# A layer-norm deviation by square root and reciprocal, and identity products ahead of the second expert stage

**Profiler page.** The page is one execution under the profiler, slowest core; times in us unless marked ns, Lnnn a source line. Parts: engine busy times, 40 slices in busy tenths (PEclk is TensorE's granted clock), DMA queues, the critical chain, the costliest instruction groups (busy, mean ns, idle before and its releaser), DMA issues.

```text
span 1142.0 us, 25281 instructions
## 1 busy us (share of the span) xinstructions
PE 946.8 (83%) x7694; PEld 771.7 (68%) x7694; DVE 751.6 (66%) x2650; ACT 604.9 (53%) x1630; POOL 622.1 (54%) x578
## 2 busy tenths in 40 slices
PE   1524999957999999989999899999898882999970
PEld 1523999955666676666776667776676651999970
DVE  4682222217999988898778897769879865333327
ACT  1200333325877788667788677877577561333320
POOL 2153444437767686557655379544385452455543
PEclk9996999988999999999999999999999995999995
DMA  7897787741577486100000000000000002677746
GB/s 207 128 99 245 207 211 207 206 102 33 102 124 125 80 142 117 15 10 30 1 2 2 1 20 20 2 2 1 2 33 6 2 20 65 200 210 208 208 139 196
DMA packets 105951, 106.57 MB, mean 93 GB/s; under 512 B 10034, under 2 KB 77748, under 8 KB 105824
## 3 DMA queue, kind: packets, MB, share of 16 engines
q1 hardware_dynamic: 96720, 86.41, 31.9%
q0 software_dynamic: 9104, 18.57, 7.0%
HBM read 65.22 MB, written 40.24 MB: 92 GB/s over the span
## 4 chain that ended last, share of the span: by engine, by line
PE 64%; DVE 19%; issue 6%; DMA 4%; ACT 3%; SPq 1%; POOL 1%; another core or an unknown queue 1%; DVEq 0%; POOLq 0%; ACTq 0%
PE bank L1438 11%; PE bank L1366 11%; PE bank L1376 10%; PE bank L1447 10%; PE bank L1463 9%; PE bank L1470 4%; DVE prob L1256 2%; DVE x_sb L1216 2%; PE bank L1299 2%; PE bank L1301 1%; PE bank L1300 1%; PE bank L1358 1%; DVE x_sb L1134 1%; ACT prob L877 1%; DVE pT L1269 1%
## 5 line engine op out<-in xcount | busy, mean ns | idle before, releaser
L791 POOL TENSOR_TENSOR prob<-prob,rsum 128x256 f32<-128x256 f32 (+3 forms) x256 | 314.8, 1255 | 194.0 <-DVE rsum L1263 193.5
L877 ACT ACTIVATE prob<-prob,negmax 128x384 f32<-128x384 f32 (+3 forms) x512 | 282.2, 553 | 95.6 <-DVE negmax L1256 93.4
L1256 DVE CUSTOM_DVE_ANT_0 prob<-bank,bias_tab 128x384 f32<-128x384 f32 (+3 forms) x512 | 230.8, 484 | 54.2 <-PE bank L1438 51.5
L836 ACT ACTIVATE hT<-bank 128x512 f32<-128x512 f32 x144 | 86.0, 597 | 254.9 <-PE bank L1366 254.9
L1438 PE MATMUL bank<-kst,qst 64*128 64x256 f32 (+2 forms) x1536 | 179.1, 350 | 29.2 <-DVE negmax L1256 14.5
L1447 PE MATMUL bank<-ident,prob 128*128 128x128 f32 x1280 | 186.6, 280 | 2.1 <-ACT pT L884 1.9
L1438 PEld LDWEIGHTS bank<-kst,qst 64*128 64x128 f32 x1536 | 116.9, 187 | 86.0 <-issue 47.4
L1123 DVE COPY yo<-bank 128x128 f32<-128x128 f32 x144 | 42.1, 292 | 193.9 <-PE bank L1376 176.8
L1447 PEld LDWEIGHTS bank<-ident,prob 128*128 128x128 f32 x1280 | 145.0, 142 | 33.9 <-issue 16.9
L1463 PE MATMUL bank<-pT,vst 128*64 128x256 f32 x1280 | 163.4, 389 | 0.8 <-ACT pT L884 0.7
L1366 PE MATMUL bank<-xrT,w1t 128*128 128x128 f32 x1152 | 155.4, 279 | 2.3 <-DMA w1t<-L_ffn_fc_w 2.3
(11 more groups left out here) (217 smaller groups left out, 1161.7 us busy)
## 6 DMA issues: line engine op xcount, KB each, us to landing
w1t<-L_ffn_fc_w SPq DMA_DIRECT2D x144, 256.0 KB
slot_dram<-fill SPq DMA_DIRECT2D x15, 975.0 KB
bias_dram<-hg SPq DMA_DIRECT2D x1, 5120.0 KB, 54.7
xr<-slot_dram SPq DMA_DIRECT2D x72, 65.0 KB
y_dram<-yo SPq DMA_DIRECT2D x72, 64.0 KB, 3.4
bias_tab<-bias_dram SPq DMA_DIRECT2D x1, 4096.0 KB, 13.3
in_tile<-y_dram SPq DMA_DIRECT2D x8, 512.0 KB, 4.6
slot_dram<-fill SPq DMA_DIRECT2D x2, 1040.0 KB
```

The costliest lines, as they stand in the source:

```text
L791: g.tensor_tensor(out=pv, in0=pv, in1=rsum[:, n % 8, hs].unsqueeze(2).to_broadcast([P, 2, (n % QT + 1) * P]), op=ALU.mult).then_inc(norm_d ...
L836: a.activation(hT[:, n % 2, :], bank[2 + n % 2][:], ACT.Gelu).then_inc(gelu_done, 1)
L877: a.activation(prob[n % 8][:, h, :], prob[n % 8][:, h, :], ACT.Exp, scale=-1.0, bias=negmax[:, i % 8:i % 8 + 1], accum_out=lsum[:, n % 8, ...
L1256: v.tensor_tensor_reduce(out=prob[n % 8][:, h, :], in0=BANK_OF["S", b, n, h // 2][h % 2][:, 0:w], in1=bias_tab[:, HG * (n // QT) + h, SEQ ...
```

**Timings so far.**

| what | value |
|---|---|
| device time, median of 3 runs (lowest, highest) | 1149.4 us (1146.57, 1151.03) |
| the profiled execution's own time | 1143.83 us |
| its span in the trace | 1142.0 us |
| mean granted TensorE clock | 0.952 |
| busy: TensorE, VectorE, ScalarE, GpSimd | 946.8 (83%), 751.6 (66%), 604.9 (53%), 622.1 (54%) us |
| chain that ended last, by engine | PE 64%, DVE 19%, issue 6%, DMA 4%, ACT 3% |

**Task.**

```python
def _layernorm(x, axis=-1, eps=1e-05):
    m = jnp.mean(x, axis=axis, keepdims=True)
    v = jnp.var(x, axis=axis, keepdims=True)
    return (x - m) / jnp.sqrt(v + eps)

def _L0_attn_ref(x, Wq, Wkv, Wout, bout, rel_emb):
    B, N, D = x.shape
    q = (x @ Wq).reshape(B, N, h, dh).transpose(0, 2, 1, 3) * scale
    kv = x @ Wkv
    k, v = (kv[..., :dh], kv[..., dh:])
    sim = jnp.einsum('bhid,bjd->bhij', q, k)
    ...
    sim = sim + bias.transpose(2, 0, 1)[None] * bias_scale
    sim = jnp.where(causal[None, None], -jnp.finfo(sim.dtype).max, sim)
    attn = jax.nn.softmax(sim, axis=-1)
    out = jnp.einsum('bhij,bjd->bhid', attn, v)
    ...
    return out @ Wout + bout

def _L0_ffn_ref(x, gate_w, fc_w, proj_w):
    gates = jax.nn.softmax(xt @ gate_w, axis=-1)
    top_v, top_i = jax.lax.top_k(gates, K)
    top_v = top_v / jnp.sum(top_v, axis=-1, keepdims=True)
    h = jnp.einsum('nd,edf->enf', xt, fc_w)
    h = jax.nn.gelu(h, approximate=False)
    eo = jnp.einsum('enf,efd->end', h, proj_w)
    ...

x = L0_attn_x                      # (8, 512, 128)
x = x + 0.5 * _L0_ffn_ref(_layernorm(x), gate_w, fc_w, proj_w)
x = x + _L0_attn_ref(_layernorm(x), Wq, Wkv, Wout, bout, rel_emb)
x = x + 0.5 * _L0_ffn_ref(_layernorm(x), gate_w, fc_w, proj_w)
```

**Patch.** The deviation is computed by one `Sqrt` on ScalarE and a reciprocal on VectorE (followed, as before, by one Newton step) in place of `Ln` and `Exp(-0.5 x)`. The cost of that ScalarE task in the scheduler's table goes from 3.4 to 3.1, which the order of the attention's tasks is computed from. The warming products become a helper, which also runs ahead of the second expert stage, behind the wait for its lists.

```diff
@@ attention_tasks
-                task(("LA", b), {"act": 3.4}, [("LS", b)])
+                task(("LA", b), {"act": 3.1}, [("LS", b)])
...
-                task(("A2", i), {"act": 3.4}, [("V2", i)])
+                task(("A2", i), {"act": 3.1}, [("V2", i)])
@@ scalar
             def ln_act(index, own):
 
                 act.wait_ge(ln_var, index + 1)
-                a.activation(lnt[:, 3, own], lnt[:, 2, own], ACT.Ln, bias=eps_t[:, 0:1]).then_inc(ln_ln, 1)
-                act.wait_ge(ln_ln, 2 * index + 1)
-                a.activation(lnt[:, 4, own], lnt[:, 3, own], ACT.Exp, scale=-0.5).then_inc(ln_ln, 1)
+                a.activation(lnt[:, 4, own], lnt[:, 2, own], ACT.Sqrt, bias=eps_t[:, 0:1]).then_inc(ln_ln, 1)
...
             def attention_act():
-                a.activation(lnt[:, 3, TILES - 1:TILES], eps_t[:], ACT.Ln, bias=eps_t[:, 0:1])
+                a.activation(lnt[:, 4, TILES - 1:TILES], eps_t[:], ACT.Sqrt, bias=eps_t[:, 0:1])
...
                         act.wait_ge(var2, b + 1)
-                        a.activation(lnt[:, 3, own], lnt[:, 2, own], ACT.Ln, bias=eps_t[:, 0:1]).then_inc(ln2, 1)
-                        act.wait_ge(ln2, 2 * b + 1)
-                        a.activation(lnt[:, 4, own], lnt[:, 3, own], ACT.Exp, scale=-0.5).then_inc(ln2, 1)
+                        a.activation(lnt[:, 4, own], lnt[:, 2, own], ACT.Sqrt, bias=eps_t[:, 0:1]).then_inc(ln2, 1)
@@ vector
             def inverse_deviation(done, index, own):
 
-                dve.wait_ge(done, 2 * index + 2)
-                y = lnt[:, 4, own]
+                dve.wait_ge(done, index + 1)
+                y = lnt[:, 3, own]
+                step_done(v.reciprocal(y, lnt[:, 4, own]))
                 step_done(v.tensor_tensor(lnt[:, 0, own], y, y, ALU.mult))
@@ tensor
+            def keep_warm(out):
+
+                for _ in range(12):
+                    t_.matmul(out[:, 0:P], ident[:], ident[:], start=True, stop=True)
+
             def ffn_pe(r):
                 if r == 0:
                     first_lists_pe()
                 pe.wait_ge(route_done, r + 1)
+                if r:
+                    keep_warm(BACK_BANK[0])
...
             def attention_pe():
                 pe.wait_ge(yo_done, ETILES)
                 pe.wait_ge(ln_var, 2)
-                for _ in range(12):
-                    t_.matmul(bank[7][:, 0:P], ident[:], ident[:], start=True, stop=True)
+                keep_warm(bank[7])
```

**Forecast.** TensorE was taken to carry the attention's chain, with small VectorE and ScalarE work at its ends and the kernel's start. Terms -1.3 - 1.3 + 0.5 = -2.1 us gave 1147.3 us, range 1140.5 to 1154.5.

**Outcome.** The kernel now needs 0.69% more time.

The kernel after the change takes 1156.35 us (median of 12 runs, 1151.58 to 1161.0) against 1148.76 us (median of 12, 1143.56 to 1151.03). The ratio is 1.0069, with a 95% interval of 1.005 to 1.0089: slower by 0.7%, outside the range forecast.

The account below looks back on a forecast made before the run.

Parts of the forecast that it names:

- The new order: Whole attention stage: the cost cut from 3.4 to 3.1 reorders the static schedule, by an unknown amount of either sign.
- The way named to the other side: Attention: the new order leaves TensorE waiting more for VectorE, which also gets the reciprocals; 1156 us; chance of slower 0.21.
- 1.3 us off the first normalisation: Kernel's start: the same logarithm and exponential pair, ending at 21.08 us, is replaced; 1.3 us gained.
- Nothing gained at the start of the attention: Attention's start: 24 identity products fill TensorE for 4.30 us from 260.38, so an earlier deviation gains 0.
- 0.5 us lost at the start of the attention: Attention's start: the exponential's table load, moved ahead of the next softmax, may cost 0.5 us.
- 1.3 us off the end of the attention: Attention's last part: deviation 1.52 us earlier, less about 0.2 for the reciprocal; output copies and last routing follow; net 1.3.
- The identity products worth 0: Ahead of the second expert stage: block ends 1.0 us late, then full clock; a tile wait at 973.75 cancels both.
- The table load is not saved: Normalisations: square root and exponential still alternate, so the load stays and moves ahead of the next softmax.

**Why the prediction was wrong.**

**The main cause.** The change lowers two costs in the table of the scheduler that fixes the order of the attention's tasks, and the resulting order (with the PSUM banks that follow from it) is slower by itself: with nothing but those two costs changed, and logarithm and exponential kept, the kernel took 1158.9 us against 1148.9 (ratio 1.0098, interval 1.0065 to 1.0132). With the costs put back and the rest of the change kept, it took 1148.5 (ratio 1.0002, 0.9983 to 1.0021). Neither the square root nor the identity products cost the time.

**How an order costs 8 us.** The path runs over three engines. A small VectorE step of the woven-in norm and routing is held until a GpSimd product ends: 0.14 to 0.35 us become 1.2 to 4.3. The softmax steps queued behind it on VectorE come late, TensorE idles 2 to 3 us, and around the end of such a gap, though not of each, its granted clock falls to half for 3.4 to 10.2 us. In the new order three such gaps (2.6, 3.0 and 2.2 us) stand within 60 us in the middle of the attention, and in all three traces of that order half clock begins within 2 us of the end of each; the granted clock from 600 to 700 us is 0.88 to 0.90, against 0.98 to 1.00 in the orders that are not slower. TensorE's idle time in the whole attention is nearly the same in every order (41 to 45 us); its busy time is 642 us in the three traces with the new order and whole products and 631 and 637 us in the two with the old one, with 34.1 to 37.5 us at half clock against 13.7 and 27.4. A third order, from costs between the two, took 1149.7 us (ratio 1.0018, 0.9996 to 1.004) with 27.3 us at half clock, so not every new order is slower.

By the Trainium skill, "SBUF — State Buffer", section "SBUF: two separate sides", VectorE and GpSimd share a port pair as an exclusive lock: a GpSimd instruction on one side, and on the other a VectorE instruction in a two-port mode or with two SBUF inputs (the latter only against a GpSimd instruction that reads SBUF); whichever starts first keeps it for the whole instruction. The traces agree that a held step ends with a GpSimd product: a 128x4 addition of two SBUF inputs took 4.15 us and ended 0.02 us after one. Two products had ended while it waited before that one, though, so it did not get its turn at the first that ended. With those products cut to one column of each head the two orders took 1096.9 and 1095.8 us, no VectorE step was over 1.2 us any more, TensorE's gaps were all under 1 us but two at the attention's start, and the order no longer mattered. This makes it likely that the held steps are what makes the orders differ, and does not isolate them, as the cut shortens the products on their own path too. That the half clock follows the gaps is read from the traces, and not without exception: before the change TensorE had two gaps of 2.3 and 2.5 us with half clock behind them and two of 2.4 and 2.7 us without. No run took the clock's fall away while keeping the gaps.

**Step by step.**

- *The new order, named but put in the sum at nothing: the step that failed.* The forecast of 1147.3 us was the time before less 2.1 us of small gains; the new order of the attention was called an amount of either sign that no row gives and added nothing. It measured about +10 us alone (1158.9 against 1148.9). The traces before could not give its sign. They could give an estimate of its size: the attention had 43.6 us of idle time and two falls of the clock of 3.4 us each behind gaps of 2.3 and 2.5 us, so each such gap was worth about 4 us, the idle time and half of the time at half clock. A range that ended at 1154.5 us and a chance of 0.21 for slower were too narrow for that. The way named to the other side, that the new order leaves TensorE waiting more for VectorE, at 1156 us, was the outcome in its time and its origin. That it met the measured 1156.4 us is luck, as no row stood behind the number, and its middle part was off: over the attention TensorE waited 0.9 us more in all (4.4 us more from 600 to 700 us, made up elsewhere) and lost the rest by running more slowly.
- *1.3 us off the first normalisation: right in kind, 1.1 us in size.* VectorE's next step began at 20.08 us instead of 21.18, and the lists of the first expert stage are done at 92.4 to 92.6 us in the six traces with the square root and at 93.5 and 93.6 in the two without.
- *Nothing gained at the start of the attention, since the identity products fill TensorE: right, and more than that.* The block began 1.5 us earlier and took 5.20 us instead of 4.30, because the clock rose no earlier. The transposes behind it came 0.6 us earlier. From the first lists to the first transpose of the attention it took 171.0 and 171.6 us with logarithm and exponential, and 171.5 to 173.5 with the square root, so the gain of 1.1 us at the kernel's start was in part or wholly given back here.
- *0.5 us lost at the start of the attention to the table load that moves ahead of the softmax: right, though no row of before stood behind it.* The load of 1.28 us now runs at 272.41 us, right ahead of the first softmax exponential, which begins at 273.70 instead of 272.88; VectorE then waits 0.46 us for ScalarE, and TensorE's next wait for VectorE is 1.73 us instead of 1.19. It is 1.72 or 1.73 us in all six traces with the square root and 1.17 and 1.19 in the two without.
- *1.3 us off the end of the attention: over-sized.* ScalarE's output copy waited 2.04 us behind the last copy before it instead of 3.03, and TensorE's wait for it fell from 1.45 to 0.48 us: 1.0 us, as the products ahead of it end only at 948.4. The stretch from the last addition to the second lists then took 21.9 to 22.1 us, against 21.7 and 21.8 with logarithm and exponential. Net 0.6 to 1.0 us.
- *The identity products worth 0: not shown wrong.* Without them the new order took 1159.6 us (1.0101) against 1156.4 (1.0069) with them, and the intervals overlap. The traces show the full clock 5.1 us behind the lists with them and 11.0 to 11.7 without, in the new order, and 2.1 to 2.4 us less time to TensorE's last record. The block ended later than forecast: the first tile's transpose stood 5.2 us behind the lists, not 4.3, as nearly all of the block ran at half clock. In the trace of before, also without them, it came 8.6 us behind the lists, so the moment varies.
- *The table load is not saved: right in the main.* Square root and exponential still alternate, with a load of 1.28 us at each switch, 30 in the kernel against 32 before. The whole of the square root and the products, in the order of before, measured 1.0002: no difference.

**What to carry to other kernels.**

Where a static schedule is computed from a table of costs, a changed cost is a change of the whole order, and has to be priced apart: run the new order under the old code, and the new code under the old order, before any of it is put down to the instructions. An order that is no worse in idle time can be worse in clock (44.5 against 43.6 us idle here, 34.1 against 13.7 us at half clock), so compare TensorE's busy time for the same records beside its idle time, and look for gaps of 2 to 3 us, not only at their sum. And where small VectorE steps take ten times their median, look at what GpSimd is doing at the moment they end.

**What the hardware showed that was not expected.**

- A VectorE step can be held through several GpSimd products in a row: the 128x4 addition of 4.15 us lay inside six that followed each other for 7.74 us, and two of them ended while it waited before the one it ended with.
- GpSimd's products in the attention stand for up to 51 us of this kernel (1147 to 1096 us when they are cut to one column, in the order of before), though GpSimd is busy for only 54% of the span.
- Gaps of TensorE of 2.2 to 3.1 us each met half clock in the traces of the new order, beginning from 1 us before the gap's end to 2 us after it, and lasting 3.4, 6.8 or 10.2 us. In the trace of before two gaps of 2.4 and 2.7 us passed without it. The same order gave 34.1, 34.1 and 37.5 us of it in the attention, the order of before 13.7 and 27.4.
- A block of 24 identity records that starts earlier does not end as much earlier: in both traces the full clock came at nearly the same moment (263.3 and 263.7 us), and what was gained in start was spent at half clock.
